# The operator weights of the first layer multiplied by the lower half of ff1 once, before the token loop

**Profiler page.** How to read it: one execution, slowest core, us unless ns; L and a number is a source line. 1 busy time by engine, 2 the same in 40 slices (tenths; PEclk the granted TensorE clock), 3 DMA queues, 4 the chain that set the end, 5 groups by cost and what they waited for, 6 DMA issues and landing times. The chain is left out here.

```text
span 2028.6 us, 37544 instructions
## 1 busy us (share of the span) xinstructions
PE 1834.8 (90%) x14430; PEld 1175.9 (58%) x14430; DVE 1481.7 (73%) x2546; ACT 1183.8 (58%) x2030; POOL 803.2 (40%) x726
## 2 busy tenths in 40 slices
PE   6998999898999999998989699999999999892786
PEld 3766679797433333346767455555555555582786
DVE  5666644755699898986987777777777777537795
ACT  3333333531168687876567677777777777523563
POOL 3456530362030320001656545544444444205576
PEclk7999999999879798999999899999999999995888
DMA  5000000201524111212669744544545555216452
GB/s 154 1 1 26 1 14 1 63 1 43 173 64 109 36 43 39 60 32 95 207 205 285 191 105 105 126 101 110 126 96 135 133 129 132 64 45 184 145 146 46
DMA packets 196963, 191.30 MB, mean 94 GB/s; under 512 B 64496, under 2 KB 155376, under 8 KB 196528
## 3 DMA queue, kind: packets, MB, share of 16 engines
q1 hardware_dynamic: 193712, 184.69, 33.8%
q0 software_dynamic: 3072, 4.20, 1.2%
HBM read 121.20 MB, written 67.37 MB: 93 GB/s over the span
## 5 line engine op out<-in xcount | busy, mean ns | idle before, releaser
L1567 POOL TENSOR_SCALAR l3h_prob<-l3h_prob,l3h_inv 128x1024 f32<-128x1024 f32 x256 | 288.3, 1126 | 320.3 <-DVE l3h_inv L1539 320.3
L1533 DVE TENSOR_REDUCE l3h_nmax<-l3h_score 128x1 f32<-128x1024 f32 x256 | 313.5, 1225 | 137.9 <-PE l3h_score L1476 137.8
L1766 DVE TENSOR_REDUCE l2h_nm<-l2h_rowb 128x1 f32<-128x1024 f32 x256 | 302.7, 1218 | 29.2 <-PE l2h_rowb L1698 28.8
L1816 ACT ACTIVATE l2h_pT<-l2h_score 128x512 f32<-128x512 f32 x512 | 273.8, 597 | 65.7 <-PE l2h_score L1714 47.9
L1557 ACT ACTIVATE l3h_prob<-l3h_score,l3h_nmax 128x1024 f32<-128x1024 f32 x256 | 285.8, 1117 | 37.7 <-DVE l3h_nmax L1533 2.8
L1499 PE MATMUL l3h_out<-l3h_pT,l3h_vs 128*64 128x512 f32 x1024 | 274.4, 617 | 0.0
L1525 ACT ACTIVATE l3h_pT<-l3h_ring 128x512 f32<-128x512 f32 x256 | 152.9, 597 | 105.1 <-PE l3h_ring L1487 104.7
L1487 PEld LDWEIGHTS l3h_ring<-ident,l3h_prob 64*128 64x128 f32 x4096 | 172.6, 138 | 35.5 <-issue 8.1
L1523 DVE COPY l3h_pT<-l3h_ring 128x512 f32<-128x512 f32 x256 | 172.2, 673 | 2.0 <-PE l3h_ring L1487 2.0
L1487 PE MATMUL l3h_ring<-ident,l3h_prob 64*128 64x64 f32 x4096 | 169.0, 222 | 2.2 <-DVE l3h_pT L1523 1.8
L1728 PE MATMUL l2h_out<-l2h_pT,l2h_vs 128*32 128x256 f32 (+1 forms) x1792 | 163.2, 439 | 0.0
(11 more groups left out here) (472 smaller groups left out, 4328.3 us busy)
## 6 DMA issues: line engine op xcount, KB each, us to landing
q3first<-l_q SPq DMA_DIRECT2D x64, 256.0 KB, 5.0
l3h_Q<-l_q SPq DMA_DIRECT2D x64, 256.0 KB, 5.0
l_q<-l3qkv_hi SPq DMA_DIRECT2D x16, 512.0 KB, 5.2
l_q<-l3qkv_lo SPq DMA_DIRECT2D x16, 512.0 KB, 4.4
l_k<-l3qkv_hi SPq DMA_DIRECT2D x16, 512.0 KB, 4.2
l_k<-l3qkv_lo SPq DMA_DIRECT2D x16, 512.0 KB, 3.3
k3first<-l_k SPq DMA_DIRECT2D x64, 128.0 KB, 5.1
l3h_vs<-l_v SPq DMA_DIRECT2D x32, 256.0 KB, 3.1
```

The source lines that it names most:

```text
L1533: dve.tensor_reduce(self.nmax[:, t % 4:t % 4 + 1], self.score[t % 2][:, :], AX.X, ALU.max, negate=True).then_inc(self.maxes, 1)
L1567: pool.tensor_scalar(self.prob[:, q, :], self.prob[:, q, :], self.inv[:, q:q + 1], self.vscale, ALU.mult, ALU.mult).then_inc(self.scaled, 1)
L1766: dve.tensor_reduce(self.nm[:, mr % 2, at:at + 1], self.rowb[h][:, :], AX.X, ALU.max, negate=True).then_inc(self.maxes, 1)
L1816: act.activation(self.pT[:, g % 4, h, c * C:(c + 1) * C], self.score[v % 3][:, :], ACT.Exp).then_inc(self.exps, 1)
```

**Starting point.**

| | before |
|---|---|
| median of 3 runs | 2032.64 us (2028.87 to 2033.11) |
| the profiled execution's own time | 2030.35 us |
| its span | 2028.6 us |
| PE busy | 1834.8 us (90%) |
| DVE busy | 1481.7 us (73%) |
| ACT busy | 1183.8 us (58%) |
| POOL busy | 803.2 us (40%) |
| mean granted TensorE clock of the span | 0.939 of full |
| L0, start until the first norm of L1 | about 0 to 210 us |
| PE busy, 0 to 25 us / 25 to 48 us | 14.67 us / 13.12 us |
| granted clock, 0 to 25 us / 25 to 48 us / 84 to 154 us | 0.98 / 0.58 / 1.00 |

**Computes.**

```python
v = jnp.einsum('bsi,ihk->bshk', inputs, values)
cumv = jnp.cumsum(v, axis=1)
denom = att * counts + EPS_ATT
attn_out = att[..., None] * cumv / denom[..., None]
attn_out = attn_out.reshape(attn_out.shape[0], S, FINAL)      # FINAL = 1024
op = attn_out @ operator + vector[:, None, :]                 # operator: 1024 x 256
concat = jnp.concatenate([inputs, op], axis=-1)
res = jax.nn.relu(concat @ ff1 + ff1_bias)                    # ff1: 512 x 256
res = res @ ff2 + ff2_bias + inputs
```

**Patch.** The product of the operator weights (1024 x 256) and the operator half of ff1 (256 x 256) is made once at the start in plain float32, 16 matmuls of 128 x 256 into banks 4, 5, 0 and 1. For it the operator is loaded turned (`opT`, turned outside like the other names that end in T). ACT copies each bank twice, rounded (`op[0]`) and exact (`merged`), and DVE takes the low part from the two. The vector times the operator half of ff1 plus the bias becomes `hbias`. `operate` now sums straight into the input of Relu, in banks 4 and 5, together with the input half of ff1; half of that goes ahead of the last two `operate` steps. The second multiplication at the end of each chunk goes, with the four ACT and two DVE operations that fed it, and ff2 sums into banks 6 and 7.

The diff, without the list of semaphore names:

```diff
@@ -308,7 +308,7 @@
         ff1 = s.sb("ff1", [P, 2 * KF, D])
-        ff1o = [s.sb(f"ff1o_{n}", [P, KF, D], F32R) for n in ("hi", "lo")]
+        hbias = s.sb("hbias", [P, KF, B])
         ff2 = s.sb("ff2", [P, KF, D])
@@ -325,25 +325,25 @@
-        oT = s.sb("oT", [P, KF, C])
-        oTp = [s.sb(f"oT_{n}", [P, KF, C], F32R) for n in ("hi", "lo")]
+        merged = s.sb("merged", [P, FT, D])
+        zero = s.sb("zero", [P, S])[:, :]
-        zero = oT[:, :, :].rearrange("p k c -> p (k c)")
-        op32 = res[:, TB:T, :]
+        opT = res[:, TB:T, :].rearrange("p t n -> p (t n)").rearrange("p (k f) -> p k f", k=KF)
...
+        vecs, vecd, mgs, mgc = (s.sem(n) for n in ("vector_sum", "vector_added", "merged_sum", "merged_copied"))
@@ -359,7 +359,7 @@
             sp.dma_start(val32, w["val"].rearrange("(k p) h d -> p k (h d)", p=P)).then_inc(vload, 16)
-            sp.dma_start(op32, w["op"].rearrange("(k p) n -> p k n", p=P)).then_inc(rload, 16)
+            sp.dma_start(opT, w["opT"].rearrange("(k p) f -> p k f", p=P)).then_inc(rload, 16)
             for t_, src in ((ff1, w["ff1"]), (ff2, w["ff2"])):
@@ -476,6 +476,15 @@
                     act.activation(sel[:, :, :], self32, ACT.Copy).then_inc(selr, 1)
+                    act.wait_ge(wload, NW)
+                    act.wait_ge(vecs, 1)
+                    for m in range(KF):
+                        act.activation(hbias[:, m, :], bank[3][:, m * B:(m + 1) * B], ACT.Identity,
+                                       bias=b1[:, m:m + 1]).then_inc(vecd, 1)
+                    for q, n in enumerate((4, 5, 0, 1)):
+                        act.wait_ge(mgs, q + 1)
+                        act.activation(op[0][:, 2 * q:2 * q + 2, :], bank[n][:, :], ACT.Copy).then_inc(whi, 1)
+                        act.activation(merged[:, 2 * q:2 * q + 2, :], bank[n][:, :], ACT.Copy).then_inc(mgc, 1)
 
@@ -483,12 +492,7 @@
 
-            act.wait_ge(rload, 16)
-            for h in range(2):
-                act.activation(op[0][:, h * FT // 2:(h + 1) * FT // 2, :], op32[:, h * FT // 2:(h + 1) * FT // 2, :],
-                               ACT.Copy).then_inc(whi, 1)
-            act.wait_ge(wload, NW)
-            act.activation(ff1o[0][:, :, :], ff1[:, KF:2 * KF, :], ACT.Copy).then_inc(whi, 1)
+            act.wait_ge(vecd, KF)
             for c in range(NC):
@@ -508,14 +512,9 @@
                 b = c * C // S
-                act.wait_ge(ops, (c + 1) * FT)
-                act.wait_ge(cum, 2 * KF)
-                for m in range(KF):
-                    act.activation(oT[:, m, :], bank[4 + m][:, :], ACT.Identity, bias=vec[:, m, b:b + 1]).then_inc(opc, 1)
-                    act.activation(oTp[0][:, m, :], bank[4 + m][:, :], ACT.Identity, bias=vec[:, m, b:b + 1]).then_inc(opc, 1)
                 for m in range(KF):
                     act.wait_ge(f1s, c * KF + m + 1)
-                    act.activation(r1[:, m, :], bank[6 + m][:, :], ACT.Relu, bias=b1[:, m:m + 1]).then_inc(f1c, 1)
+                    act.activation(r1[:, m, :], bank[4 + m][:, :], ACT.Relu, bias=hbias[:, m, b:b + 1]).then_inc(f1c, 1)
                 if c == 0:
@@ -548,10 +547,28 @@
                     turn(c + 2)
+            pe.wait_ge(wload, NW)
+            for m in range(KF):
+                for k in range(KF):
+                    mm = pe.matmul(bank[3][:, m * B:(m + 1) * B], ff1[:, KF + k, m * P:(m + 1) * P], vec[:, k, :],
+                                   start=k == 0, stop=k == KF - 1)
+            mm.then_inc(vecs, 1)
+            pe.wait_ge(rload, 16)
+            for q, n in enumerate((4, 5, 0, 1)):
+                if q == 2:
+                    pe.wait_ge(attexp, 2)
+                for i in range(2):
+                    f = 2 * q + i
+                    for k in range(KF):
+                        mm = pe.matmul(bank[n][:, i * D:(i + 1) * D], opT[:, k, f * P:(f + 1) * P], ff1[:, KF + k, :],
+                                       start=k == 0, stop=k == KF - 1)
+                mm.then_inc(mgs, 1)
             pe.wait_ge(vlo, KF)
 
             def values(c, j):
                 n = c * FT + j
+                if n == 1:
+                    pe.wait_ge(vecd, KF)
                 if n >= 2:
@@ -567,7 +584,8 @@
                         pe.wait_ge(selr, 1)
-                        pe.wait_ge(attexp, 2)
+                        pe.wait_ge(whi, KF + 4)
+                        pe.wait_ge(mgc, 4)
                 if n >= 2:
@@ -579,15 +597,23 @@
                 if c >= 1 and j == 0:
-                    pe.wait_ge(f2d, c * TC)
+                    pe.wait_ge(f1c, c * KF)
                 for m in range(KF):
                     for p_, (x, y) in enumerate(PASSES):
                         mm = pe.matmul(bank[4 + m][:, :], op[x][:, j, m * P:(m + 1) * P], ap[y][:, n % 3, :],
-                                       start=j == 0 and p_ == 0, stop=j == FT - 1 and p_ == 2)
+                                       start=j == 0 and p_ == 0, stop=m == 0 and j == FT - 1 and p_ == 2)
+                    if m == 0 and j == FT - 1:
+                        mm.then_inc(f1s, 1)
                 mm.then_inc(ops, 1)
 
+            def inputs(c, m):
+                for k in range(KF):
+                    mm = pe.matmul(bank[4 + m][:, :], ff1[:, k, m * P:(m + 1) * P], xT[:, k, c * C:(c + 1) * C],
+                                   start=False, stop=m == KF - 1 and k == KF - 1)
+                if m == KF - 1:
+                    mm.then_inc(f1s, 1)
+
             for c in range(NC):
-                cc = slice(c * C, (c + 1) * C)
                 pe.wait_ge(chi, (c + 1) * KF)
@@ -602,34 +628,27 @@
                         elif c == 1:
+                            pe.wait_ge(f2d, c * TC)
                             later.pe_cols(pe)
                         elif c == 2:
+                            pe.wait_ge(f2d, c * TC)
                             later.pe_rows(pe)
+                inputs(c, 0)
                 for j in range(FT - 2, FT):
                     operate(c, j)
+                inputs(c, 1)
                 if c == 0:
-                    pe.wait_ge(wload, NW)
                     film.wait_read(pe)
-                    pe.wait_ge(olo, 3)
                 elif c == 1:
                     later.wait_cols_read(pe)
                 elif c == 2:
                     later.wait_rows_read(pe)
-                for m in range(KF):
-                    for k in range(KF):
-                        pe.matmul(bank[6 + m][:, :], ff1[:, k, m * P:(m + 1) * P], xT[:, k, cc], start=k == 0, stop=False)
-                pe.wait_ge(opc, (c + 1) * 2 * KF)
-                pe.wait_ge(ohi, (c + 1) * KF)
-                for m in range(KF):
-                    for k in range(KF):
-                        for p_, (x, y) in enumerate(PASSES):
-                            mm = pe.matmul(bank[6 + m][:, :], ff1o[x][:, k, m * P:(m + 1) * P], oTp[y][:, k, :],
-                                           start=False, stop=k == KF - 1 and p_ == 2)
-                    mm.then_inc(f1s, 1)
+                if c == NC - 1:
+                    pe.wait_ge(f2d, c * TC)
                 pe.wait_ge(f1c, (c + 1) * KF)
                 for t in range(TC):
                     for k in range(KF):
-                        mm = pe.matmul(bank[4 + t // 2][:, (t % 2) * D:(t % 2 + 1) * D], r1[:, k, t * P:(t + 1) * P],
+                        mm = pe.matmul(bank[6 + t // 2][:, (t % 2) * D:(t % 2 + 1) * D], r1[:, k, t * P:(t + 1) * P],
                                        ff2[:, k, :], start=k == 0, stop=k == KF - 1)
@@ -703,11 +722,10 @@
             for h in range(2):
-                dve.wait_ge(whi, KF + h + 1)
+                dve.wait_ge(whi, KF + 2 * h + 2)
+                dve.wait_ge(mgc, 2 * h + 2)
                 at = slice(h * FT // 2, (h + 1) * FT // 2)
-                dve.tensor_tensor(op[1][:, at, :], op32[:, at, :], op[0][:, at, :].bitcast(F32), ALU.subtract).then_inc(olo, 1)
-            dve.wait_ge(whi, KF + 3)
-            dve.tensor_tensor(ff1o[1][:, :, :], ff1[:, KF:2 * KF, :], ff1o[0][:, :, :].bitcast(F32), ALU.subtract).then_inc(olo, 1)
+                dve.tensor_tensor(op[1][:, at, :], merged[:, at, :], op[0][:, at, :].bitcast(F32), ALU.subtract).then_inc(olo, 1)
             def layernorm_stats(c):
@@ -755,9 +773,6 @@
                     csum_lo(c + 1)
-                dve.wait_ge(opc, (c + 1) * 2 * KF)
-                for m in range(KF):
-                    dve.tensor_tensor(oTp[1][:, m, :], oT[:, m, :], oTp[0][:, m, :].bitcast(F32), ALU.subtract).then_inc(ohi, 1)
                 if c + 1 < NC:
@@ -766,7 +781,7 @@
                     to = X if c == NC - 1 else res
-                    dve.tensor_tensor(to[:, tt, :], bank[4 + t // 2][:, (t % 2) * D:(t % 2 + 1) * D], res[:, tt, :],
+                    dve.tensor_tensor(to[:, tt, :], bank[6 + t // 2][:, (t % 2) * D:(t % 2 + 1) * D], res[:, tt, :],
                                       ALU.add).then_inc(f2d, 1)
@@ -3060,7 +3075,7 @@
```

(11 more changed lines are left out.)

**Effect.** Change in run time: -1.0%.

| | before | after |
|---|---|---|
| median | 2030.76 us (4 runs, 2020.85 to 2033.11) | 2008.45 us (4 runs, 2005.84 to 2008.76) |
| ratio to before | | 0.9897, 95% interval 0.9862 to 0.9931 |
| span of the profiled execution | 2028.6 us | 2006.4 us |
| mean granted clock of the span | 0.939 | 0.937 |

The kernel became 22.3 us faster by the medians, 22.2 us by the spans and 21 us by the ratio, whose interval is 14 to 28 us; so the whole time can't settle terms of a few us. The following rows of the timeline of the kernel after, PE at the end of the second chunk, answer to the earlier trace rows. The columns are start, us, engine, line, operands and [idle before].

What follows compares the result with a forecast made beforehand. In L0, PE's order of work was taken to bound a chunk's inside and the making of factor rows the next chunk's first spread. Ends 18, first product 2.9 and clock 1.5 gave 22.4 us: 2010 us, 8 in 10 between 2003 and 2018.

Steps and rivals of the forecast that it cites:

- The ends: At L0's four chunk ends, less PE work and earlier factor rows win 5.2 + 3.7 + 3.7 + 5.4 = 18 us.
- PE's way to ff2: From a chunk's last operate step to ff2, PE needs 2.6 us in place of 9.0, 6.4 us less per chunk.
- POOL's norm bounds the two middle ends: Before the third and fourth chunk, POOL's layer norm runs to 122.3, low rows came from 125.97: only about 3.7 us won.
- The start: At L0's start, DVE skips ff1's low part and the operator's high part is ready: first product some 2.9 us earlier.
- 1.5 us for the clock: At the start, a PE that idles less may keep its full clock; counted as 1.5 us.
- The merged product: At the start, 16 added matmuls of 128x256 cost PE about 7.4 us, which fit in its idle time.
- L0's gain is the kernel's gain: The change acts in L0 alone, and its terms there make up the whole 22.4 us.
- The way to a slower kernel: At the start, a half-clock or weight-waiting merged product delays first values and spread over 20 us: about 2038 us; slower 0.02.

**Why the prediction was right, and where its sum was not.**

The prediction was 2010 us with a range of 2003 to 2018, a gain of 22.4 us; 2008.45 us was measured, a gain of 22.3. The main cause of the gain is that the second multiplication at each chunk's end is gone, with the four ACT and two DVE operations that had to run before it. A kernel with only that removal (without the merged product, which is left out of its result, and without the early input sums) started L1 at 192.9 us in place of 210.9 and took 2014.11 us, where the kernel before took 2034.55 us on the same chip (ratio 0.9916, 0.9887 to 0.9945, where the whole change has 0.9897). The four ends alone, from the last operate step of a chunk to the first spread of the next, became 16.0 us shorter in it. Some 1.8 us of its start are an earlier arrival of inputs in that execution and no work of the change.

- **The ends, forecast 5.2 + 3.7 + 3.7 + 5.4 = 18 us: right in kind, 19.2 us measured** (4.56, 4.30, 4.29 and 6.05 us). It was right that PE's way to ff2 becomes 6.4 us shorter and that part of this isn't won: from the last operate step to ff2 it went from 9.01 to 2.74 us, and a new PE wait of 1.83 us stands before the third and the fourth chunk's spread.
- **That POOL's norm bounds the two middle ends: right in the culprit, wrong in the way.** The factor rows of the next chunk are made by DVE, their low part by POOL behind its layer norm, and the prediction let that part follow the norm directly. In the trace POOL is done and waits 0.56 us for DVE, whose row operations (a product and a rounded copy) take 0.54 and 0.70 us beside the norm and 0.28 and 0.21 us without it. With the norm cut to one feature both waits went and each of the two ends became 1.7 us shorter. The Trainium skill, page "SBUF — State Buffer", section "SBUF: two separate sides", says that VectorE with two SBUF inputs or in a two-port mode and GpSimd lock each other out of a shared pair of ports; the longer times of the product and the copy agree with it.
- **PE's work or the chain around it:** put back alone, the twelve passes per chunk lengthened the ends by 6.5 us of the 19.2. With the early input sums put back behind the last operate step, the ends grew by 3.2 us. The remaining 9.5 us are by subtraction the chain PSUM, ACT, DVE, PE that had stood between; it wasn't put back by itself.
- **The start, forecast 2.9 us and 1.5 us for the clock: 4.06 us measured** at the end of the first chunk's operate steps. The merged product took 7.15 us where 7.4 were reckoned, and the later values were hidden by a wait for the factor rows. The values that wait for the first product start 3.33 us earlier (2.9 forecast), and only 0.7 us come after that. The granted clock from 25 to 48 us did rise, from 0.58 to 0.91, but behind thin matmuls it fell to half for 8 passes before and 10 after; the 1.5 us for the clock weren't priced apart from the 2.9. Against the kernel with the old start, with the earlier arrival in that one's execution taken off, the start brings 4.0 us until the first chunk's operate steps end and 1.9 us until L1 starts, the rest being lost to clock falls that also differ between executions of the same code.
- **The term that was missing: that what is won at an end is kept.** The sum took the insides of the chunks, from the first spread to the last operate step, as constant. They became 4.9 us longer (83.1 to 88.05 us for three). About 0.8 us of it is the moved half of the input sums, which fills a wait of PE for POOL's low part of `aT` (1.25 us before). The other 4.1 us are 21 passes at the lower clock level, 1.2 GHz in place of 2.4: the granted clock was 0.89 and 0.94 in two of the insides where it had been 1.00. With both input halves late, ends 3.2 us longer and PE busier in them (8.72 us of the 9.9 us of the second end; 7.00 of 9.7 after the change), the clock stayed at 1.00 and the insides were 83.2 us. Five profiles with the early half all show such falls and three without it show none; in which chunk they come changed between two executions of the same code. They came right behind thin matmuls, or right behind the 1.8 us wait of PE that POOL's norm causes. The Trainium skill, page "TensorE: Matmul & The Clock Gate", section "What's actually happening", says that the clock gate is set by how busy PE has been lately; the falls behind that wait agree with it. With the twelve passes back PE was busiest of all (9.63 of the 10.5 us of the first end) and the second chunk ran at 0.94 all the same, so why the early half goes with the falls is not shown.
- **That L0's gain is the kernel's gain: not so.** L0 brought 18.3 us until L1's first transposition (19.2 at the ends, 4.1 at the start, 4.9 lost inside), not the 22.4 forecast. The other 3.9 us are the balance of unchanged code: 1.7 us until L1's first attention score, 0.8 us until L2's heads, 5.8 us in L2's heads (380.9 us before, 375.1 after), and 4.4 us lost in what follows them. With L1 started 4.4 us later by products that nobody reads, the heads took 388.2 us and the kernel 2023.8 us, by the ratios to the kernel before 11 us more than after the change. So that the sum met the measured gain within 0.1 us is chance: a gain in L0 forecast 4.1 us too large, and 3.9 us of unchanged code that nobody forecast.
- **The way to a slower kernel** that was named, a merged product that runs at half clock or waits for its weights, did not occur: it started at 21.57 us right behind the scores, and the granted clock in the first 25 us was 1.00. It did hold up the first values by 2.9 us, which a wait swallowed.

**What to carry to other kernels.**

Where two weight matrices meet without a nonlinearity between them, their product made once in idle time of the start takes a whole PSUM, ACT, DVE and PE round out of each chunk, and the round weighs more than its matmuls: 6.5 us of 19.2 were the matmuls here. To see how much of a shortened end is kept, look for the engine that makes the next chunk's first operand, and for a third engine that slows it. Work moved ahead into a wait is nearly free (1.8 us for 0.2 to 0.4 us here) as long as the clock stays full. Price a change by marks inside the trace at the border of its stage and not by the whole time alone, when unchanged stages move by 5 to 13 us with the clock; and take two profiles of the same code before a difference of 2 us between insides is read as an effect.

**What the runs showed of the hardware that was not expected.**

- The granted clock fell for 7 to 13 passes at a time inside chunks in all five kernels that sum half of the inputs early (insides at 0.89 or 0.94), and never in the three that don't, one of which (both halves late) gives PE just the work of the kernel after. Between these two, 3.2 us were won at the ends and 4.8 us lost inside.
- In the third and fourth chunk the falls came 0.7 to 1.6 us behind a 1.8 us wait of PE, in four of six such waits; with waits of 0.3 us or none there was no fall in ten chunks.
- The same heads stage of L2 took 375.1 to 388.2 us in eight kernels that differ only in L0. The granted clock tells them apart: from 200 to 250 us after its start it was 1.00 in the two at 375 us, 0.86 in the four at 381, 0.83 at 385.3 and 0.76 at 388.2.
- DVE operations of 16 x 128 went from 0.28 to 0.54 us (product) and from 0.21 to 0.63 or 0.70 us (rounded copy) while POOL worked on 128 x 256 tiles beside them; a reciprocal of the same size took 0.93 or 0.94 us either way.
